# Cutting each 129-position sequence 65 + 64 for the values and the turned keys of a linear-attention phase, in place of 128 positions and a gathered last row

## The chip, the cores and the metric

The kernel runs on one core of a Trainium2 chip. The metric is the device time in microseconds (us) of one execution of the whole program. Times and counts below come from a profile of one execution of the kernel before the change, and from three timed runs of it.

## The reference, cut to what matters

The program is a vision tower of four levels on 64 sequences of 129 positions and 64 channels, all in 32-bit floats. The change lies in the attention part of level 1, which has four layers. One layer is:

```
h = layernorm(x, g1, b1)
q, k, v = h @ Wq, h @ Wk, h @ Wv            # 8 heads of 8 channels
q = softmax(q, over the 8 channels) / sqrt(8)
k = softmax(k, over the 129 positions)
ctx = einsum('bhnd,bhne->bhde', k, v)       # a sum over the 129 positions n
x = x + einsum('bhnd,bhde->bhne', q, ctx) @ Wo + bo
```

Level 1 goes on with a norm and an MLP of the same layer, and the three other levels stand before and behind it. None of them is touched.

## The kernel before

A tile of activations has 128 partitions: two sequences of 64 channels, one in each half of the partitions. So there are 32 pairs of sequences (`PAIRS`), each 129 columns wide (`SEQ`). `linear_attention_phase` (L2151) works on three pairs at a time, a *trio*: 11 trios per layer, of which the last has two pairs, and four layers.

Each engine has its own queue, written out by hand as a loop over stages `s`, so that an engine works on several trios in one stage. TensorE's queue in stage `s` is: `turn_keys(s-1)`, `attend(s-3)`, `keys(s)`, `context(s-2)`, `queries(s)`, `project(s-4)`, `turn_queries(s-2)`, `values(s)` (L2305 to L2321). ScalarE's is `copy_keys(s-1)`, `copy_mixed(s-3)`, `exp_keys(s)`, `exp_queries(s)`, `copy_values(s)` (L2365 to L2373). VectorE and GpSimd do the rest of the two softmaxes, the mask on the context, and the last addition. The queues meet by semaphores alone, and each queue is strictly in order as written.

The context is a sum over positions, so keys and values must have the positions on their partitions. There are 128 partitions and 129 positions. The values come out of their matmul that way: `values` uses 128 columns of `hn` as the stationary operand (the weights) and streams the 128 columns of `wv`. The keys come out the other way round, because their softmax runs along positions, so `turn_keys` transposes `exp(k)` with TensorE against an identity: one transpose for each pair, of positions 0 to 127, and one more for position 128 of the three pairs at once, three weight columns wide. Position 128 of the values is computed ahead of the loop for all 32 pairs by one matmul (L2304), copied to `v_row` by ScalarE, and laid out by three DMAs into `v_ends` (3 partitions, zero outside each pair's own block; GpSimd zeroes it in the first layer only). `context(t)` then starts with two matmuls on 3 partitions and 192 columns, one per half (L2267), and adds for each pair and half one matmul on 128 partitions and 64 columns (L2272).

A matmul in 32-bit floats is executed as two passes, each with its own load of weights, and the trace has a record for each; a transpose is one pass. The number of moving columns of a pass, rows of weights (its partitions, K) and columns of weights (M) stand in a row as `K*M KxN`: `128*64 128x64` is K = 128, M = 64 and 64 moving columns.

The values have a PSUM tile of their own (`v_ps`), and so have the turned keys (`ek_ps`): `values(t)` waits for the copy of the values of trio t-1, and `turn_keys(t)` for the exponentials of trio t and the copy of the turned keys of trio t-1.

Of the kernel before, what the change touches and what calls it, by code (L numbers as in the profile page):

```python
# [19 lines left out]
P = 128  # L20
D = 64
# [2126 lines left out]
TRIOS = -(-PAIRS // TRIO)  # L2148


def linear_attention_phase(tower, hn, acc, maps, out_bias, v_ends, fresh):  # L2151
# [5 lines left out]
    trio_rows = [len(range(j, PAIRS, TRIO)) for j in range(TRIO)]  # L2157
    with phase(tower) as ph:
# [9 lines left out]
        vt = [ph.sb(f"vt{r}", [P, TRIO, P]) for r in three]  # L2168
        ek_t = [ph.sb(f"ek_t{r}", [P, TRIO + 1, P]) for r in two]
        v_row = ph.sb("v_row", [PAIRS, P])  # L2170
# [4 lines left out]
        v_ps, ek_ps = ph.ps("v"), ph.ps("ek")  # L2175
        ends_made, ends_copied, ends_cleared = [ph.counts(1) for _ in range(3)]
        ends_landed = ph.counts(16 * TRIO)
# [3 lines left out]
        v_made, v_copied, ek_turned, ek_copied = [ph.counts(TRIOS) for _ in range(4)]  # L2181
# [32 lines left out]
        def lasts(buf):  # L2214
            return buf[:].rearrange("p (j t) -> p j t", t=SEQ)[:, :, P]

# [3 lines left out]
        with nc.Block() as block:  # L2220
            @block.tensor
            def _(pe):
# [16 lines left out]
                def values(t):  # L2239
                    if t >= 1:  # L2240
                        pe.wait_ge(v_copied.sem, v_copied.at(t))
                    for j in range(pairs[t]):
                        at = first(t) + j * SEQ
                        mm = pe.matmul(v_ps[:, j * P:(j + 1) * P], hn[:, at:at + P], wv[:], start=True, stop=True)
                    mm.then_inc(v_made.sem, 1)

                def turn_keys(t):
                    pe.wait_ge(k_exped.sem, k_exped.at(t + 1))
                    if t >= 1:
                        pe.wait_ge(ek_copied.sem, ek_copied.at(t))  # L2250
                    else:
                        pe.transpose(ek_ps[:, TRIO * P:BANK], tower.ident[:], tower.ident[:])
                    for j in range(pairs[t]):
                        pe.transpose(ek_ps[:, j * P:(j + 1) * P], ek[t % 2][:, j, 0:P], tower.ident[:])
                    pe.transpose(ek_ps[0:pairs[t], TRIO * P:BANK], ek[t % 2][:, 0:pairs[t], P],
                                 tower.ident[:]).then_inc(ek_turned.sem, 1)

                def context(t):
                    pe.wait_ge(ek_copied.sem, ek_copied.at(t + 1))
                    pe.wait_ge(v_copied.sem, v_copied.at(t + 1))  # L2260
                    if t >= 1:
                        pe.wait_ge(ctx_ready.sem, ctx_ready.at(t))
                    else:
                        pe.wait_ge(ends_landed.sem, ends_landed.at(16 * TRIO))
                    n = pairs[t]
                    for g in two:
                        pe.matmul(c_ps[half(g), 0:n * D].rearrange("p (j e) -> p j e", e=D),  # L2267
                                  ek_t[t % 2][0:n, TRIO, half(g)], v_ends[0:n, t, 0:n, half(g)],
                                  start=True, stop=False)
                    for j in range(n):  # L2270
                        for g in two:
                            mm = pe.matmul(c_ps[half(g), j * D:(j + 1) * D], ek_t[t % 2][:, j, half(g)],  # L2272
                                           vt[t % 3][:, j, half(g)], start=False, stop=j == n - 1)
                    mm.then_inc(ctx_made.sem, 1)
# [197 lines left out]
        if not fresh:  # L2472
            ends_cleared.total = 0
# [1436 lines left out]
```

## Time and profile before

| | |
|---|---|
| median of 3 timed runs | 3340.73 us (3340.31 to 3340.78) |
| time of the profiled execution | 3340.73 us |
| its span, first to last instruction of the program | 3338.9 us |
| TensorE, matmuls | busy 3045.4 us, 91% of the span |
| VectorE, ScalarE, GpSimd | 64%, 53% and 35% |
| mean granted TensorE clock | 0.967 of full speed |

The span is 1.8 us shorter than the execution, and the time of the profiled execution is the median itself. Busy shares are means over a program of many stages, so they don't say what bounds the stage of the change; the rows below do. Busy time of TensorE counts overlapping passes once, and the end of each pass is modelled.

### The profile page before, as it was taken

The page shows a single profiled execution, that of the slowest core. Times are in us where ns is not written, and L with a number is a line of the kernel's source. Part 1 is how long each engine was busy: PE and PEld are TensorE (multiplying, and loading weights), DVE is VectorE, ACT ScalarE, POOL GpSimd, SP SyncE. Part 2 cuts the span into 40 slices and gives each one's busy share as a digit, 9 for nine tenths or more (in the row PEclk, how much of TensorE's full clock was granted, in tenths as well). Part 3 has the DMA queues.
Part 4 walks back from the last instruction along what each step waited for, and adds up shares of the span by engine and source line. Part 5 has one row for each costly group of instructions (what it writes and reads, how often), then busy time and mean ns, then how long its engine had stood idle before and what let it go on. Part 6 is the DMA issues. An engine that isn't in the chain of part 4 may idle for free. (4 is left out here: it accounts for less than half of the span.)

```text
span 3338.9 us, 60593 instructions
## 1 busy us (share of the span) xinstructions
PE 3045.4 (91%) x22307; PEld 1885.5 (56%) x22307; DVE 2144.7 (64%) x4177; ACT 1768.1 (53%) x3895; POOL 1174.2 (35%) x1167
## 2 busy tenths in 40 slices
PE   7999989999999999989888889996799999989999
PEld 6999857446465554357455533334466566655444
DVE  7999745016364553358568544445899999965777
ACT  1323245665756566556525433334566666655666
POOL 4666511001010011027257322223677777750000
PEclk9999989999999999999999999997899999999999
DMA  2000000000000000000000032210100000003776
GB/s 88 15 20 11 1 19 12 1 7 2 7 4 4 4 5 6 2 7 2 9 1 1 25 65 56 56 33 16 25 12 5 4 5 5 4 16 37 72 67 65
DMA packets 75645, 66.40 MB, mean 20 GB/s; under 512 B 20502, under 2 KB 70840, under 8 KB 74936
## 3 DMA queue, kind: packets, MB, share of 16 engines
q1 hardware_dynamic: 75352, 62.52, 11.0%
q8 instruction: 181, 2.97, 0.4%
q14 instruction: 112, 0.92, 0.1%
HBM read 55.58 MB, written 2.51 MB: 17 GB/s over the span
## 5 line engine op out<-in xcount | busy, mean ns | idle before, releaser
L707 ACT ACTIVATE p_hidden<-p_hid_ps,net_bias 128x344 f32<-128x344 f32 x816 | 382.7, 549 | 230.5 <-PE p_hid_ps L654 171.4
L680 PE MATMUL p_y_ps<-p_hidden,net_down 128*64 128x344 f32 x1632 | 287.8, 466 | 2.1 <-DVE p_hidden L756 1.9
L654 PE MATMUL p_hid_ps<-xn,net_up 64*128 64x344 f32 x1248 | 242.3, 490 | 8.1 <-PEq L316 4.6
L2785 DVE TENSOR_TENSOR p_hid<-p_silu,p_pair_ps 128x344 f32<-128x344 f32 x288 | 134.7, 509 | 172.9 <-PE p_pair_ps L2734 95.1
L756 DVE TENSOR_TENSOR p_hidden<-p_hidden,p_row 128x344 f32<-128x344 f32 x384 | 175.3, 513 | 78.3 <-ACT p_hidden L707 45.1
L2766 ACT ACTIVATE p_silu<-p_pair_ps 128x344 f32<-128x344 f32 x288 | 116.0, 454 | 201.3 <-PE p_pair_ps L2723 201.3
L1919 POOL TENSOR_TENSOR p_rot<-p_rot,p_cross 128x512 f32<-128x512 f32 x128 | 160.4, 1275 | 126.5 <-DVE p_cross L2074 126.5
L2470 POOL TENSOR_TENSOR p_qt<-p_qt,p_q_sum 97x512 f32<-97x512 f32 (+1 forms) x44 | 46.4, 1054 | 445.3 <-DVE p_q_sum L2413 445.3
L680 PEld LDWEIGHTS p_y_ps<-p_hidden,net_down 128*64 128x64 f32 x1632 | 103.7, 136 | 160.3 <-issue 49.5
L1932 POOL TENSOR_TENSOR p_prob<-p_prob,p_total 128x1024 f32<-128x1024 f32 (+1 forms) x128 | 185.5, 1470 | 12.4 <-DVE p_total L2100 12.4
L2712 POOL TENSOR_TENSOR p_weighted<-routed_hn,p_row 128x344 f32<-128x344 f32 x96 | 88.9, 946 | 262.0 <-PE p_pair_ps L2739 206.5
L654 PEld LDWEIGHTS p_hid_ps<-xn,net_up 64*128 64x128 f32 x1248 | 106.3, 190 | 128.6 <-ACT p_hidden L707 77.0
L1160 POOL TENSOR_TENSOR p_prob<-p_prob,p_total 128x516 f32<-128x516 f32 (+1 forms) x128 | 130.9, 1044 | 84.9 <-DVE p_total L1282 84.9
L154 PE MATMUL p_var_ps<-p_square,average 128*128 128x344 f32 x360 | 141.1, 477 | 3.7 <-ACT p_square L174 3.6
L1926 POOL TENSOR_TENSOR p_rot<-p_rot,p_root 128x1024 f32<-128x1024 f32 x64 | 121.7, 1902 | 38.7 <-ACT p_root L1970 38.4
L2097 DVE TENSOR_REDUCE p_total<-p_prob 128x8 f32<-128x1024 f32 (+1 forms) x128 | 115.6, 945 | 21.6 <-ACT p_prob L1988 21.6
L1799 PE MATMUL p_early_ps<-shared_keys,p_q_t 64*128 64x64 f32 x1024 | 128.6, 266 | 0.0
L1799 PE MATMUL p_late_ps<-shared_keys,p_q_t 64*128 64x128 f32 x1024 | 128.3, 272 | 0.0
L1799 PEld LDWEIGHTS p_late_ps<-shared_keys,p_q_t 64*128 64x128 f32 x1024 | 126.2, 189 | 0.0
L1799 PEld LDWEIGHTS p_early_ps<-shared_keys,p_q_t 64*128 64x128 f32 x1024 | 125.7, 190 | 0.0
L2943 PE MATMUL p_c_ps<-p_in,p_crossed 128*128 128x128 f32 (+1 forms) x768 | 125.7, 286 | 0.0
L174 ACT ACTIVATE p_square<-p_centered_ps 128x344 f32<-128x344 f32 x168 | 75.8, 451 | 82.4 <-PE p_centered_ps L147 80.5
(475 smaller groups left out, 7978.2 us busy)
## 6 DMA issues: line engine op xcount, KB each, us to landing
p_row<-gated_rows SPq DMA_DIRECT2D x192, 86.0 KB, 2.9
p_row<-mark_rows SPq DMA_DIRECT2D x192, 86.0 KB, 10.6
tok_x<-in_tok_x SPq DMA_DIRECT2D x11, 384.0 KB, 3.1
out<-h SPq DMA_DIRECT2D x12, 172.0 KB, 3.4
shared_value_pairs<-shared_values SPq DMA_DIRECT2D x16, 128.0 KB, 2.5
p_swapped<-xn SPq DMA_DIRECT2D x64, 32.0 KB, 1.9
p_x<-in_tok_x SPq DMA_DIRECT2D x5, 384.0 KB, 3.1
p_kinds<-in_tok_c3w SPq DMA_DIRECT2D x1, 1280.0 KB
```

The lines of the kernel that those rows point to most:

```text
L154: pe.matmul(var_ps[t % banks][:, 0:TILE], tower.average[:], square[t % ring][:], start=True, stop=True).then_inc(var_ready.sem, 1)
L654: mm = pe.matmul(hid_ps[k % ring][:, 0:TILE], w_up[half(g), n, :], x[half(g), cols(t)], start=True, stop=not experts or by_rows)
L680: mm = pe.matmul(y_ps[u][half(g), 0:TILE], w_down[:, n, :], hid[k % hidden_ring][:], start=n == 0, stop=last and not experts)
L707: act.activation(hid[k % hidden_ring][:], hid_ps[k % ring][:, 0:TILE], func, bias=b_up[:, n:n + 1]).then_inc(act_done.sem, 1)
L756: dve.tensor_tensor(hid[k % hidden_ring][:], hid[k % hidden_ring][:], row[x % row_ring][:, g, :], ALU.mult).then_inc(masked.sem, 1)
L1160: pool.tensor_tensor(p[:], p[:], total[(j - 1) % 2][:, g, :, None] .to_broadcast([P, HEADS, seen]), ALU.mult).then_inc(scaled.sem, 1)
L1799: return pe.matmul(ps[:, c * wide:(c + 1) * wide], q, keys_t[half(p), b, 0:wide], start=False, stop=i == 3)
L1919: pool.tensor_tensor(a[:, :, s, :], a[:, :, s, :], x[:, :, 1 - s, :], ALU.add).then_inc(added.sem, 1)
L1926: pool.tensor_tensor(r, r, root[n % ring_q][:, :, None].to_broadcast([P, Q_HEADS, D]), ALU.mult).then_inc(normed.sem, 1)
L1932: pool.tensor_tensor(p[:], p[:], total[n % 2][:, ty, :, None].to_broadcast([P, MS, wide]), ALU.mult).then_inc(scaled.sem, 1)
L2785: dve.tensor_tensor(hid[n % ring_h][g][:], silu[n % 2][g][:], c_of(n, g)[:, 0:TILE], ALU.mult).then_inc(hid_ready.sem, 1)
L2943: pe.matmul(sides[:, :, side, :].rearrange("p n (b i) -> p n b i", i=half_rows), weights, shifted(group, y, s), start=False, stop=closes[0 ...
```

## The change

`CUTS` cuts the 129 positions of each sequence in 0 to 64 (65 positions) and 65 to 128 (64 positions). Each cut has its own PSUM tile, `t_ps[0]` and `t_ps[1]`, that values and turned keys use in turn; the count of PSUM tiles stays at eight.

- `values(t)` makes for each cut a matmul per pair: six matmuls for a trio in place of three, of 65 or 64 weight columns. Each cut waits until ScalarE has copied the turned keys of trio t-1 out of its tile.
- `turn_keys(t)` makes for each cut a transpose per pair: six in place of four. Each cut waits until ScalarE has copied the values of the same trio t out of its tile.
- `context(t)` makes for each pair, cut and half one matmul: 12 on 65 or 64 partitions, in place of 2 on 3 partitions and 6 on 128.
- `copy_keys` and `copy_values` are two copies each in place of one.
- The matmul ahead of the loop, the copy to `v_row`, the three DMAs and the memset of `v_ends` are gone.

```
@@ -2146,15 +2146,15 @@
 GROUP = 8
 TRIO = 3
 TRIOS = -(-PAIRS // TRIO)
-
-
-def linear_attention_phase(tower, hn, acc, maps, out_bias, v_ends, fresh):
+CUTS = ((0, 65), (65, SEQ))
+
+
+def linear_attention_phase(tower, hn, acc, maps, out_bias):
...
-        vt = [ph.sb(f"vt{r}", [P, TRIO, P]) for r in three]
-        ek_t = [ph.sb(f"ek_t{r}", [P, TRIO + 1, P]) for r in two]
-        v_row = ph.sb("v_row", [PAIRS, P])
+        vt = [ph.sb(f"vt{r}", [65, 2, TRIO, P]) for r in three]
+        ek_t = [ph.sb(f"ek_t{r}", [65, 2, TRIO, P]) for r in two]
         ctx = [ph.sb(f"ctx{r}", [P, TRIO, D]) for r in two]
...
-        v_ps, ek_ps = ph.ps("v"), ph.ps("ek")
-        ends_made, ends_copied, ends_cleared = [ph.counts(1) for _ in range(3)]
-        ends_landed = ph.counts(16 * TRIO)
+        t_ps = [ph.ps(f"t{c}") for c in two]
...
-        v_made, v_copied, ek_turned, ek_copied = [ph.counts(TRIOS) for _ in range(4)]
+        v_made, v_copied, ek_turned, ek_copied = [ph.counts(2 * TRIOS) for _ in range(4)]
...
@@ -2237,40 +2231,34 @@
                     mm.then_inc(qt_made.sem, 1)
 
                 def values(t):
-                    if t >= 1:
-                        pe.wait_ge(v_copied.sem, v_copied.at(t))
-                    for j in range(pairs[t]):
-                        at = first(t) + j * SEQ
-                        mm = pe.matmul(v_ps[:, j * P:(j + 1) * P], hn[:, at:at + P], wv[:], start=True, stop=True)
-                    mm.then_inc(v_made.sem, 1)
+                    for c, (a, b) in enumerate(CUTS):
+                        if t >= 1:
+                            pe.wait_ge(ek_copied.sem, ek_copied.at(2 * t - 1 + c))
+                        for j in range(pairs[t]):
+                            at = first(t) + j * SEQ
+                            mm = pe.matmul(t_ps[c][0:b - a, j * P:(j + 1) * P], hn[:, at + a:at + b], wv[:],
+                                           start=True, stop=True)
+                        mm.then_inc(v_made.sem, 1)
 
                 def turn_keys(t):
                     pe.wait_ge(k_exped.sem, k_exped.at(t + 1))
-                    if t >= 1:
-                        pe.wait_ge(ek_copied.sem, ek_copied.at(t))
-                    else:
-                        pe.transpose(ek_ps[:, TRIO * P:BANK], tower.ident[:], tower.ident[:])
-                    for j in range(pairs[t]):
-                        pe.transpose(ek_ps[:, j * P:(j + 1) * P], ek[t % 2][:, j, 0:P], tower.ident[:])
-                    pe.transpose(ek_ps[0:pairs[t], TRIO * P:BANK], ek[t % 2][:, 0:pairs[t], P],
-                                 tower.ident[:]).then_inc(ek_turned.sem, 1)
+                    for c, (a, b) in enumerate(CUTS):
+                        pe.wait_ge(v_copied.sem, v_copied.at(2 * t + 1 + c))
+                        for j in range(pairs[t]):
+                            mm = pe.transpose(t_ps[c][0:b - a, j * P:(j + 1) * P], ek[t % 2][:, j, a:b],
+                                              tower.ident[:])
+                        mm.then_inc(ek_turned.sem, 1)
 
                 def context(t):
-                    pe.wait_ge(ek_copied.sem, ek_copied.at(t + 1))
-                    pe.wait_ge(v_copied.sem, v_copied.at(t + 1))
+                    pe.wait_ge(ek_copied.sem, ek_copied.at(2 * t + 2))
+                    pe.wait_ge(v_copied.sem, v_copied.at(2 * t + 2))
                     if t >= 1:
                         pe.wait_ge(ctx_ready.sem, ctx_ready.at(t))
-                    else:
-                        pe.wait_ge(ends_landed.sem, ends_landed.at(16 * TRIO))
-                    n = pairs[t]
-                    for g in two:
-                        pe.matmul(c_ps[half(g), 0:n * D].rearrange("p (j e) -> p j e", e=D),
-                                  ek_t[t % 2][0:n, TRIO, half(g)], v_ends[0:n, t, 0:n, half(g)],
-                                  start=True, stop=False)
-                    for j in range(n):
-                        for g in two:
-                            mm = pe.matmul(c_ps[half(g), j * D:(j + 1) * D], ek_t[t % 2][:, j, half(g)],
-                                           vt[t % 3][:, j, half(g)], start=False, stop=j == n - 1)
+                    for j in range(pairs[t]):
+                        for c, (a, b) in enumerate(CUTS):
+                            for g in two:
+                                mm = pe.matmul(c_ps[half(g), j * D:(j + 1) * D], ek_t[t % 2][0:b - a, c, j, half(g)],
+                                               vt[t % 3][0:b - a, c, j, half(g)], start=c == 0, stop=c == 1)
                     mm.then_inc(ctx_made.sem, 1)
...
-                pe.matmul(y_ps[0:PAIRS, 0:P], lasts(hn), wv[:], start=True, stop=True).then_inc(ends_made.sem, 1)
...
             @block.scalar
             def _(act):
                 def copy_keys(t):
-                    act.wait_ge(ek_turned.sem, ek_turned.at(t + 1))
-                    if t >= 2:
-                        act.wait_ge(ctx_made.sem, ctx_made.at(t - 1))
-                    act.activation(ek_t[t % 2][:], ek_ps[:].rearrange("p (j n) -> p j n", n=P),
-                                   ACT.Copy).then_inc(ek_copied.sem, 1)
+                    for c, (a, b) in enumerate(CUTS):
+                        act.wait_ge(ek_turned.sem, ek_turned.at(2 * t + 1 + c))
+                        if t >= 2:
+                            act.wait_ge(ctx_made.sem, ctx_made.at(t - 1))
+                        act.activation(ek_t[t % 2][0:b - a, c, 0:pairs[t], :],
+                                       t_ps[c][0:b - a, 0:pairs[t] * P].rearrange("p (j n) -> p j n", n=P),
+                                       ACT.Copy).then_inc(ek_copied.sem, 1)
 
                 def copy_values(t):
-                    act.wait_ge(v_made.sem, v_made.at(t + 1))
-                    if t >= 3:
-                        act.wait_ge(ctx_made.sem, ctx_made.at(t - 2))
-                    act.activation(vt[t % 3][:, 0:pairs[t], :],
-                                   v_ps[:, 0:pairs[t] * P].rearrange("p (j n) -> p j n", n=P),
-                                   ACT.Copy).then_inc(v_copied.sem, 1)
+                    for c, (a, b) in enumerate(CUTS):
+                        act.wait_ge(v_made.sem, v_made.at(2 * t + 1 + c))
+                        if t >= 3:
+                            act.wait_ge(ctx_made.sem, ctx_made.at(t - 2))
+                        act.activation(vt[t % 3][0:b - a, c, 0:pairs[t], :],
+                                       t_ps[c][0:b - a, 0:pairs[t] * P].rearrange("p (j n) -> p j n", n=P),
+                                       ACT.Copy).then_inc(v_copied.sem, 1)
...
-                        act.wait_ge(ek_turned.sem, ek_turned.at(t - 1))
+                        act.wait_ge(ek_turned.sem, ek_turned.at(2 * t - 2))
...
-                act.wait_ge(ends_made.sem, ends_made.at(1))
-                act.activation(v_row[:], y_ps[0:PAIRS, 0:P], ACT.Copy).then_inc(ends_copied.sem, 1)
...
-            @block.sync
-            def _(sp):
-                sp.wait_ge(ends_copied.sem, ends_copied.at(1))
-                if fresh:
-                    sp.wait_ge(ends_cleared.sem, ends_cleared.at(1))
-                for j in range(TRIO):
-                    sp.dma_start(v_ends[j:j + 1, 0:trio_rows[j], j, :],
-                                 v_row[j:PAIRS:TRIO, :]).then_inc(ends_landed.sem, 16)
-
             @block.gpsimd
             def _(pool):
-                if fresh:
-                    pool.memset(v_ends[:], 0.0).then_inc(ends_cleared.sem, 1)
                 for t in range(TRIOS):
...
```

## Rows read from the trace of the kernel before

**Rows 1.** Span and mean granted clock of the core.

```profile
core 0: 3338.9 us, clock 0.967
```

**Rows 2.** Busy time by engine: one trio, then the phase's first layer; clock behind them.

```profile
794.80:800.60 5.80, 5.80 (x56) 4.18 (x54) 4.48 (x10) 3.15 (x11) 1.07 (x1) 1.00 0.00 0
769.00:837.00 68.00, 62.81 (x581) 45.44 (x581) 48.37 (x100) 34.16 (x109) 15.20 (x12) 1.00 0.01 2
```

**Rows 3.** Timeline of TensorE's matmuls, one period: start, length (both us), line, operands.

```profile
796.62 1.11 PE L2235 MATMUL p_qt_ps<-lin_wq,lin_hn 128*97 128x128 f32 x8
797.58 0.81 PE L2301 MATMUL p_y_ps<-p_at,lin_wo 128*128 128x387 f32 x2
798.23 0.50 PE L2282 MATMUL p_q_ps<-ident,p_qt 97*128 97x97 f32 x4
798.57 0.86 PE L2244 MATMUL p_v_ps<-lin_wv,lin_hn 128*128 128x128 f32 x6
799.26 0.49 PE L2254 MATMUL p_ek_ps<-ident,p_ek 128*128 128x128 f32 x3
799.59 0.27 PE L2255 MATMUL p_ek_ps<-ident,p_ek 128*3 128x128 f32 x1
799.79 0.88 PE L2293 MATMUL p_at_ps<-p_q,p_ctx 64*64 64x129 f32 x12
800.60 0.92 PE L2226 MATMUL p_k_ps<-lin_hn,lin_wk 128*128 128x387 f32 x2
801.45 0.54 PE L2267 MATMUL p_c_ps<-lin_v_ends,p_ek_t 3*64 3x192 f32 x4
801.92 0.57 PE L2272 MATMUL p_c_ps<-p_vt,p_ek_t 128*64 128x64 f32 x12
802.42 0.35 PE L2235 MATMUL p_qt_ps<-lin_wq,lin_hn 128*97 128x128 f32 x1
```

**Rows 4.** Timeline of TensorE in short windows, where K or M changes.

```profile
801.66 0.33 PE L2267 MATMUL p_c_ps<-lin_v_ends,p_ek_t 3*64 3x192 f32 x2
801.92 0.28 PE L2272 MATMUL p_c_ps<-p_vt,p_ek_t 128*64 128x64 f32 x2
...
2101.27 0.81 PE L2739 MATMUL p_pair_ps<-p_weighted,gated_w_rest 64*64 64x344 f32 x8
2102.01 0.51 PE L2749 MATMUL p_y_ps<-p_hid,gated_w 128*64 128x344 f32 x2
...
2102.01 0.80 PE L2749 MATMUL p_y_ps<-p_hid,gated_w 128*64 128x344 f32 x4
```

**Rows 5.** Timeline of ScalarE behind the queries of 802.42.

```profile
805.02 0.63 ACT L2353 ACTIVATE p_qt<-p_qt 97x512 f32<-97x512 f32 x1 [1.71 <-DVE p_qt L2400]
805.56 0.47 ACT L2336 ACTIVATE p_vt<-p_v_ps 128x384 f32<-128x384 f32 x1
805.93 0.59 ACT L2329 ACTIVATE p_ek_t<-p_ek_ps 128x512 f32<-128x512 f32 x1
806.51 0.49 ACT L2360 ACTIVATE p_at<-p_at_ps 128x387 f32<-128x387 f32 x1
```

**Rows 6.** Timeline of the first layer's start: ScalarE, then TensorE.

```profile
776.79 0.20 ACT L2346 ACTIVATION_READ_ACCUMULATOR p_ek<-p_k_ps,p_low 128x1 f32 x1
...
769.84 0.40 PE L2304 MATMUL p_y_ps<-lin_wv,lin_hn 128*32 128x128 f32 x2 [0.91 <-PEq L134]
770.17 0.59 PE L2226 MATMUL p_k_ps<-lin_hn,lin_wk 128*128 128x387 f32 x1
...
777.05 0.55 PE L2254 MATMUL p_ek_ps<-ident,p_ek 128*128 128x128 f32 x3 [1.15 <-ACT p_ek L2346]
...
778.29 0.54 PE L2267 MATMUL p_c_ps<-lin_v_ends,p_ek_t 3*64 3x192 f32 x4
```

**Rows 7.** Timeline of TensorE in two norm phases, the same four passes in each.

```profile
748.99 1.40 PE L147 MATMUL p_centered_ps<-xn,center 128*128 128x344 f32 x4 [1.09 <-PEq L134]
...
1273.64 2.09 PE L147 MATMUL p_centered_ps<-xn,center 128*128 128x344 f32 x4 [0.84 <-PEq L2220]
```

More of the change, by code:

```diff
@@ L2156, in linear_attention_phase @@
     most = 97
-    trio_rows = [len(range(j, PAIRS, TRIO)) for j in range(TRIO)]
     with phase(tower) as ph:
@@ L2212, in per_group @@
             return buf[t % 2][0:rows, 0:n], buf[t % 2][0:rows, 0:n, None].to_broadcast([rows, n, GROUP])
-        def lasts(buf):
-            return buf[:].rearrange("p (j t) -> p j t", t=SEQ)[:, :, P]
         def by_pair(ap, t):
@@ L2471, in _ @@
                         q_scaled.sem, 1)
-        if not fresh:
-            ends_cleared.total = 0
 def linear_tower(tower, nc, h, x, column):
@@ L2480, in linear_tower @@
         hn = stack.enter_context(nc.sbuf_tensor("lin_hn", [P, COLS], F32))
-        v_ends = stack.enter_context(nc.sbuf_tensor("lin_v_ends", [TRIO, TRIOS, TRIO, P], F32))
         with ExitStack() as inner:
@@ L2488, in linear_tower @@
                 norm_phase(tower, x, hn, 1e-5, gamma=column(f"L1_g1{l}"), beta=column(f"L1_b1{l}"), loads=maps.loads)
-                linear_attention_phase(tower, hn, x, maps, column(f"L1_bo{l}"), v_ends, l == 0)
+                linear_attention_phase(tower, hn, x, maps, column(f"L1_bo{l}"))
             with ExitStack() as layer:
```

## The prediction, made before the change had run

> **What bounds the kernel now.** I read first the span and the clock [rows 1]: the program has long stages in a row, so what the change is worth is read from its own stage. Next the busy time by engine in one trio, and in the first of the four attention phases [rows 2]. In the steady part TensorE is busy 5.80 of 5.80 us, with VectorE at 4.48 and ScalarE at 3.15, and the clock is granted in full. TensorE has no idle time there, so anything added to its queue lengthens the period, and anything removed shortens it. Last the timeline of one period [rows 3]: from the queries at 796.62 to the next at 802.42 is 5.80 us. Where one group's last pass ends and the next group's last pass ends gives the price of each group, with its waits and changeovers: project 0.66, turn_queries 0.34, values 0.70, turn_keys 0.43, attend 0.81, keys 0.85, the 3-row matmuls of context 0.47, its other matmuls 0.50, queries 1.04. They add up to 5.80.
>
> **What a pass costs.** Three 128-column transposes start at 799.26 and the fourth at 799.59 [rows 3], so a pass of 128 moving columns costs 0.11. The fourth has three weight columns where the others have 128, and from the end of the third, 799.75, to its own, 799.86, is 0.11 as well. So the price goes by moving columns, and a narrower weight operand saves nothing. In context the two halves write to different partitions and run side by side: the first two passes end at 802.20 [rows 4], all 12 at 802.49 [rows 3], so five more couples took 0.29, 0.058 a couple of 64 columns.
>
> **What a changeover costs.** Where K or M goes to another size class, a gap opens. The last 3-row pass ends at 801.99 and the first couple on 128 rows at 802.20 [rows 4]: 0.21, of which 0.06 is the couple itself, so 0.15 for the changeover. At 2102 only K changes, 64 to 128, with M at 64: from 2102.08 to 2102.52 is 0.44, the next couple of the same kind takes 0.29 (0.80 less 0.51), again 0.15 [rows 4]. But project (M = 128) behind queries (M = 97) takes 0.66 for its 774 columns, which is just their price at 0.11 per 128; values (K = 128) behind turn_queries (K = 97) take 0.70 for six passes, 0.04 over the price; and the transpose with M = 3 shows no gap at all [rows 3]. So I take 65 to 128 as one class, and transposes as always in the full one.
>
> **The change part by part**, for a full trio:
>
> - *values*. Twelve passes of 128 moving columns for six: 6 × 0.11 = +0.66. The second cut has 64 weight columns, another class than the 65 of the first: +0.15. All three pairs of the second cut write partitions 0 to 63, so they can't run side by side. 0.70 becomes 1.51.
> - *turn_keys*. Six passes for four, +0.22, and a changeover back to the full class, +0.15: 0.81 for 0.43, before any wait.
> - *context*. Six visits (three pairs, two cuts), each two couples of 64 columns, 0.116, and K changes between 65 (class of 128) and 64 at each visit: 6 × (0.15 + 0.116) = 1.60 for 0.97, so +0.63. This is the one cost that nothing in the diff's counts of operations shows. Bounds for the changeovers inside: 0 if K alone didn't matter (then 0.85 for 0.97), 0.15 by the row at 2102, and I take the row.
> - These make +1.82, a period of 7.62.
> - *The new wait*. `values(t)` is the last group of a stage and `turn_keys(t)` the first of the next, so they are neighbours in the queue, and now the second waits for ScalarE's copies of the first. The copies stand behind exp_queries(t) on ScalarE, and that behind VectorE's q_lowered. Let E be the end of queries, 803.53 (802.42 + 1.11). In the rows exp_queries starts at 805.02, released by VectorE's subtraction (L2400), and copy_values at 805.56 = E + 2.03 [rows 5]. A copy of 384 columns takes 0.47, and the next may start 0.37 later. First cut: its values are made at about E + 1.70, the copy runs from E + 2.03 to E + 2.50. Second cut: TensorE ends it at E + 0.66 + 0.34 + 1.51 = E + 2.51; ScalarE sees that 0.05 later (attend ends at 800.67 [rows 3], a period on at 806.47, and its copy starts at 806.51 [rows 5]), copies to E + 3.03. From ScalarE's end to TensorE's restart is 0.06, and three transposes then take 0.55 (776.99, 777.05, 777.60 [rows 6]). So turn_keys ends at E + 3.64; without a wait it would be E + 3.32, and before it was E + 2.13. The wait costs 0.32 in each trio. Behind it in the queue stand attend, keys, context and queries, so the whole loop moves: nothing covers it. Bounds: 0 from below (ScalarE faster than its row), and 0.32 + 0.37 from above, if ScalarE is late by one more exp_queries (0.54, 805.02 to 805.56).
> - *Copies on ScalarE*: two of 0.47 for one of 0.47, and two of 0.47 for one of 0.59. It has 2.65 us idle in a period [rows 2]; nothing but the wait above comes of it. The copy of turned keys is needed a stage later. Copies on 65 partitions I take at the time of 128: 97 partitions and 512 columns cost 0.63 where 128 and 512 cost 0.59 [rows 5].
> - *VectorE and GpSimd*: untouched, and with a longer period idler.
> - *What goes*: the matmul ahead of the loop, 769.84 to 770.17, −0.33 a layer, on the path [rows 6]. The copy to v_row, the DMAs and the memset lie beside other work: context(0) starts at 778.29 right behind keys, with no idle time ahead of it [rows 6], so nothing waited for the DMAs, and dropping them gives nothing.
>
> Sum: 1.82 + 0.32 = +2.14 for a full trio. With the last trio at two thirds, a layer has 10.67: +22.8. Less 0.33, and less 0.5 for the start, where TensorE idles 1.15 ahead of the second turn_keys [rows 6] and can take part of the added passes (between 0 and 1.15; the middle): +22.0 a layer, +88 for four. On 3340.7 (the profiled execution is the median itself) that is **3428 us**.
>
> **The Trainium skill on one of these steps.** At 2102 the columns of the weights stay at 64 and only the rows double, and 0.15 is lost [rows 4]. "TensorEngine Tiling (Array Packing)", Key Properties, has a mode told apart by rows as well as by columns, and says that a change of mode, not of tile alone, drains the engine. It speaks against rival 1 below, which I would otherwise give 15 in 100. By rule and row the sum is +88; with changes of K free it would be +56.
>
> **The rivals.**
>
> 1. *A change of K alone is free inside context.* Then five changeovers go, −0.75 a trio, −32 us: 3396. For it: nothing in this phase has 64 and 128 rows next to each other. Against: the row at 2102, another phase but the same engine. 8 in 100.
> 2. *ScalarE is later than its row.* The copies of the first cut wait for one instruction more, because VectorE's share of the loop stretches with the rest: +0.37 a trio, +16 us: 3444. For it: the copies end a chain of five hand-overs, each of which I took from another state of the queues. Against: every engine but TensorE idles more than before. 8 in 100.
> 3. *Passes of the second cut of values run side by side.* Its weights have 64 columns, as in context, where couples do so. Then it is made 3 × 0.11 sooner, at E + 2.18; the copies follow one another, the second from E + 2.40 to E + 2.87; turn_keys ends at E + 3.48, −0.16 a trio, −7 us: 3421. Against: the couples in context write different partitions [rows 4], and the three pairs here the same ones. 3 in 100. The same page, Theoretical Speedup, offers up to twice the rate where the weight operand has 64 columns or fewer; read on this cut, that is this rival.
> 4. *The clock falls.* TensorE now waits and changes over more. The same four passes took 1.40 in one norm phase and 2.09 just behind the fourth attention phase [rows 7]. If all of TensorE's steady work in the four phases went at half speed, its 7.62 would be 15.2, and the total +88 + 42.7 × 7.6 = +412, 3753. Against: with six changeovers a period the clock stood at 1.00, and over a whole phase with its idle ends too [rows 2]. 3 in 100 for more than 20 us.
> 5. *Not slower.* What could pay for 88 us? The removed 3-row matmuls give at most 0.47 × 42.7 = 20 us, and they are in the sum. The one pool that is large enough is the clock elsewhere: 3.3% of 3339 us [rows 1], 110 us of full-speed work. Every later stage moves, and with it where the clock drops. It decides if four fifths of what the drops cost vanish; they stand in other stages, whose waits stay as they are. 1 in 100.
>
> **How the numbers follow.** The forecast's case has the remaining 77 in 100, with its own error: ±0.3 a trio on the wait and the changeovers, ±13 us, so 3415 to 3441. The range takes in rivals 1, 2 and 3: 3396 to 3446; with what the forecast's own error leaves out, some 15 in 100 lie outside. A change of 0.2%, 6.7 us, is about what a measurement of this kernel can tell from none. Only rival 5 reaches that side, half of it on each of "faster" and "same": faster 0.01, same 0.01, slower 0.98.
>
> **What the changed profile would show.** Period of a trio 7.9 us (5.80 before). Values as 12 passes, 1.5 us from the end of turn_queries. A gap ahead of the second cut's transposes, released by ScalarE's copy of values, with some 0.3 us lost. Context as six visits, 1.6 us. If context takes 0.85, rival 1 holds; if turn_keys ends later than 3.7 behind queries, rival 2; if the clock reads under 0.97 in the phase, rival 4. I would be wrong if the passes of 64 or 65 weight columns were cheaper than those of 128, or if the start and end of each phase, of which I worked out little, took more than a trio's share.

## The result: slower by 2.6%, and the profile after

| | before | after |
|---|---|---|
| median | 3340.52 us (3339.65 to 3340.78, 4 runs) | 3425.82 us (3423.56 to 3431.12, 4 runs) |
| profiled execution | 3340.73 us | 3423.85 us |
| its span | 3338.9 us | 3422.1 us |

The ratio after to before is 1.0257, its 95% interval 1.0241 to 1.0273: +85.3 us, where +88 had been forecast. The new span and clock, the counterpart of [rows 1]:

```profile
core 0: 3422.1 us, clock 0.969
```

Next, busy time by engine, over one period of a trio and over the first of the four attention phases (start and end, length, busy us and count of PE, PEld, DVE, ACT, POOL, then the granted clock). They answer to [rows 2].

```profile
797.93:805.75 7.82, 7.63 (x74) 5.49 (x70) 4.48 (x9) 4.00 (x13) 1.07 (x1) 1.00 0.01 3
770.00:860.00 90.00, 81.82 (x749) 59.28 (x749) 49.01 (x99) 42.58 (x130) 11.59 (x11) 1.00 0.00 1
```

TensorE had no idle time in a period of 5.80 before; it is now idle for 7.82 − 7.63 = 0.19. VectorE's 4.48 is to the hundredth what it was. The clock is granted in full. TensorE's timeline of that period (start, length, line, shapes, and in brackets the idle time before it and who ended it) answers to [rows 3]:

```profile
797.93 1.11 PE L2229 MATMUL p_qt_ps<-lin_wq,lin_hn 128*97 128x128 f32 x8
798.89 0.82 PE L2289 MATMUL p_y_ps<-p_at,lin_wo 128*128 128x387 f32 x2
799.54 0.50 PE L2270 MATMUL p_q_ps<-ident,p_qt 97*128 97x97 f32 x4
799.87 1.62 PE L2239 MATMUL p_t_ps<-lin_wv,lin_hn 128*65 128x128 f32 x12
801.68 0.90 PE L2248 MATMUL p_t_ps<-ident,p_ek 128*65 128x128 f32 x6 [0.19 <-ACT p_vt L2326]
802.52 0.88 PE L2281 MATMUL p_at_ps<-p_q,p_ctx 64*64 64x129 f32 x12
803.33 0.92 PE L2220 MATMUL p_k_ps<-lin_hn,lin_wk 128*128 128x387 f32 x2
804.17 1.65 PE L2260 MATMUL p_c_ps<-p_vt,p_ek_t 65*64 65x64 f32 x24
805.75 1.11 PE L2229 MATMUL p_qt_ps<-lin_wq,lin_hn 128*97 128x128 f32 x8
```

Read from end to end (start plus length of one row less that of the row before), as the prediction did:

| group | before | forecast | after |
|---|---|---|---|
| project | 0.66 | 0.66 | 0.67 |
| turn_queries | 0.34 | 0.34 | 0.33 |
| values | 0.70 | 1.51 | 1.45 |
| turn_keys, with its wait | 0.43 | 0.81 + 0.32 | 1.09 |
| attend | 0.81 | 0.81 | 0.82 |
| keys | 0.85 | 0.85 | 0.85 |
| context | 0.97 | 1.60 | 1.57 |
| queries | 1.04 | 1.04 | 1.04 |
| period | 5.80 | 7.94 | 7.82 |

ScalarE in the same period, the counterpart of [rows 5]:

```profile
800.54 0.63 ACT L2343 ACTIVATE p_qt<-p_qt 97x512 f32<-97x512 f32 x1 [2.32 <-DVE p_qt L2388]
801.07 0.94 ACT L2326 ACTIVATE p_vt<-p_t_ps 65x384 f32<-65x384 f32 x2
802.24 0.87 ACT L2317 ACTIVATE p_ek_t<-p_t_ps 65x384 f32<-65x384 f32 x2 [0.22 <-PE p_t_ps L2248]
803.44 0.49 ACT L2350 ACTIVATE p_at<-p_at_ps 128x387 f32<-128x387 f32 x1 [0.34 <-PE p_at_ps L2281]
```

Queries end at 797.93 + 1.11 = 799.04, and the first copy of values starts 2.03 behind that, to the hundredth the figure of the prediction. The two copies are done at 802.01, and turn_keys, whose second half waits for the second, at 802.58, 3.54 behind queries (3.64 forecast). The idle time shows at another place than forecast: 0.19 ahead of the first half, released by the first copy, and not ahead of the second, where the six transposes lose only 0.08 (0.90 here, 0.82 in experiment 3, which has no wait).

The start of a layer, the counterpart of [rows 6]:

```profile
770.01 0.89 PE L2220 MATMUL p_k_ps<-lin_hn,lin_wk 128*128 128x387 f32 x2 [0.92 <-PEq L134]
...
771.60 1.62 PE L2239 MATMUL p_t_ps<-lin_wv,lin_hn 128*65 128x128 f32 x12
774.40 0.84 PE L2248 MATMUL p_t_ps<-ident,p_ek 128*65 128x128 f32 x6 [1.18 <-ACT p_vt L2326]
...
779.41 0.84 PE L2248 MATMUL p_t_ps<-ident,p_ek 128*65 128x128 f32 x6 [1.18 <-ACT p_vt L2326]
...
860.09 1.39 PE L147 MATMUL p_centered_ps<-xn,center 128*128 128x344 f32 x4 [0.84 <-PEq L2214]
```

The wait for the copy of values is 1.18 in the first two stages; in the next two it is 0.84 and 0.85 (turn_keys at 786.16 and 793.92), and then the 0.19 of the steady part. From the layer's first matmul to the first of the next norm (L147) are 90.08 us here, 69.00 before. This length is the yardstick for all that follows; the four layers together:

| | four attention phases | a layer |
|---|---|---|
| before | 276.0 us | 69.0 |
| after | 364.2 (three of 90.1, one of 93.9) | 91.0; 90.1 without the drop of the clock |

The 93.9 is the second layer, in which the granted clock fell for a while:

```profile
946.00:1029.40 83.40, 77.53 (x693) 54.73 (x692) 42.56 (x87) 36.14 (x109) 10.30 (x10) 0.93 0.01 1
```

So the phases account for +88.2 of the +83.1 between the two profiled executions: 4 × 21.1 = 84.4 from the change, 3.8 from that drop, and some −5 from stages that the change doesn't touch. Of these, the stretch behind the fourth attention phase is 6.6 shorter and the one between the second and the third 1.5 longer; both hold drops of the clock, which fell otherwise in the two executions.

### The profile page after: what moved, and what is told of

The parts are those of the page before. It is cut to its first block and busy times, and to the rows that moved or that the text cites. A ratio compares the mean times of both kernels' runs of the same rounds, so it can differ in the third digit from the quotient of the medians.

```text
span 3422.1 us, 62042 instructions
## 1 busy us (share of the span) xinstructions
PE 3107.2 (91%) x22950; PEld 1935.5 (57%) x22971; DVE 2148.8 (63%) x4177; ACT 1799.2 (53%) x3979; POOL 1170.2 (34%) x1166
```

## The experiments

Each kernel ran on the same chip as the kernel before, whose median on that chip is given beside it; experiments 1 to 4, 5 to 8 and 9 to 11 had a chip each. "Phases" is the sum of the four attention phases in the profiled execution.

**1 to 4: parts of the change mended, one by one.** In `e1_k_padded` both cuts of context use 65 rows; row 64 of the second cut is zero, so that the sums stay the same. No change of K is left inside context.

```
+                for buf in (*ek_t, *vt):
+                    pool.memset(buf[64:65, 1, :, :], 0.0).then_inc(padded.sem, 1)
...
-                                mm = pe.matmul(..., ek_t[t % 2][0:b - a, c, j, half(g)], vt[t % 3][0:b - a, c, j, half(g)], ...)
+                                mm = pe.matmul(..., ek_t[t % 2][:, c, j, half(g)], vt[t % 3][:, c, j, half(g)], ...)
```

> The changed kernel, with the second cut's tiles padded to 65 partitions (a row of zeros, set once a layer), so that all 24 passes of context run on K = 65. Theory (each change of K between 65 and 64 costs 0.15): five of context's six changeovers go, context takes 0.83 to 0.85 us in place of 1.57, the period falls from 7.82 to 7.08, and the time by 0.74 x 42.7 = 32 us, 3394. Rival (a change of K alone is free, and context's 1.57 is the price of 24 short passes): context and the time stay, 3426.

`e2_k_m_padded` adds the same for the weight columns of values: the second cut also takes 65, so M stays in one class.

```
+                            m = b - a if t * TRIO + j == PAIRS - 1 else 65
-                            mm = pe.matmul(t_ps[c][0:b - a, j * P:(j + 1) * P], hn[:, at + a:at + b], wv[:],
+                            mm = pe.matmul(t_ps[c][0:m, j * P:(j + 1) * P], hn[:, at + a:at + a + m], wv[:],
```

> As the kernel with K padded, and the second cut of values also made with 65 weight columns (the 65th is a neighbour's position, met by a row of zeros in the turned keys), but for the last pair of a layer. Theory (a change of M between 65 and 64 costs 0.15 and lies on the path, since ScalarE's copy of the second cut waits for it): values 1.31 to 1.36 us in place of 1.45, 0.11 to 0.15 x 42.7 = 5 to 6 us less than with K alone padded, some 3388. Rival (the wait for the copies hides it): no difference to K alone padded, 3394.

`e3_values_early` is the change with another order: TensorE makes values right behind queries, ScalarE copies them ahead of exp_queries.

```
                     if s < TRIOS:
                         queries(s)
+                        values(s)
...
-                    if s < TRIOS:
-                        values(s)
...
                         exp_keys(s)
-                        exp_queries(s)
                         copy_values(s)
+                        exp_queries(s)
```

> The changed kernel with values(s) moved in TensorE's queue from the end of the stage to right behind queries(s), and copy_values(s) in ScalarE's queue ahead of exp_queries(s). The work is the same. Theory (turn_keys waits 0.28 us in each trio for the copies of values): turn_keys takes 0.66 from the end of turn_queries, the period falls from 7.82 to about 7.57, one changeover being 0.05 dearer in its new place, and the time by 10 to 12 us, 3415. Rival (the gap ahead of the transposes is the changeover alone, and waiting costs nothing): within 3 us of 3426. Second rival (exp_queries, now behind the copies, starts 0.4 later and becomes the bound): at or above 3426.

`e4_all_mended` has all three edits.

> Padding of K and M and the early values together. What is left of the change is the added passes: values 6 x 0.11, turned keys 2 x 0.11, context 0.85 in place of 0.97. Theory (the terms add up): period 5.80 + 0.66 + 0.22 - 0.12 = 6.56, +0.76 x 42.7 = 32 us less 4 x 0.7 for start and end, so 3370. Rival (a term I haven't named holds part of the 85 us): above 3380. Rival (narrow passes are cheaper once the waits are gone): below 3360.

| | median (range, runs), us | before | ratio, 95% interval | period | phases |
|---|---|---|---|---|---|
| after | 3425.82 (3423.56 to 3431.12, 4) | 3340.52 | 1.0257, 1.0241 to 1.0273 | 7.82 | 360.3 at the full clock |
| e1 | 3422.61 (3387.29 to 3423.72, 4) | 3340.19 | 1.0214, 1.0147 to 1.0282 | 7.08 | 329.3 |
| e2 | 3387.46 (3383.93 to 3415.74, 4) | 3340.19 | 1.0153, 1.0091 to 1.0215 | 7.04 | 327.9 |
| e3 | 3423.04 (3405.90 to 3441.70, 4) | 3340.19 | 1.0242, 1.0171 to 1.0314 | 7.69 | 344.8 |
| e4 | 3361.54 (3358.90 to 3394.94, 10) | 3340.19 | 1.0074, 1.0044 to 1.0103 | 6.62 | 302.7 |

In e1, context reads so on TensorE's timeline (keys, then context):

```profile
801.67 0.92 PE L2221 MATMUL p_k_ps<-lin_hn,lin_wk 128*128 128x387 f32 x2
802.52 0.92 PE L2263 MATMUL p_c_ps<-p_vt,p_ek_t 65*64 65x64 f32 x24
```

24 passes from 802.59 to 803.44 are 0.85, for 1.57 in the changed kernel (804.25 to 805.82). Inside the period the only difference is that 64 rows have become 65, and it is worth 0.72 a trio, 31.0 us in the phases: five changeovers of 0.144. That decides against the prediction's rival 1. That the median fell by 3 us only is another matter, to which experiments 9 and 10 come.

e2 took the changeover out of values, too, and won 1.4 us in the phases of the 6.4 that 0.15 a trio would be. The next two groups, in e1 and in e2:

```profile
798.21 1.62 PE L2240 MATMUL p_t_ps<-lin_wv,lin_hn 128*65 128x128 f32 x12
800.03 0.90 PE L2249 MATMUL p_t_ps<-ident,p_ek 128*65 128x128 f32 x6 [0.19 <-ACT p_vt L2329]
```

```profile
805.43 1.48 PE L2241 MATMUL p_t_ps<-lin_wv,lin_hn 128*65 128x128 f32 x12
807.24 0.84 PE L2250 MATMUL p_t_ps<-ident,p_ek 128*65 128x128 f32 x6 [0.34 <-ACT p_vt L2330]
```

Values is 0.14 shorter, the wait behind it 0.15 longer. The wait ends when ScalarE has copied, and ScalarE starts to copy 2.03 behind queries, whatever TensorE did meanwhile. So the changeovers of values and turn_keys and the wait are not terms that add up: each covers the other.

e3 shows the wait by itself. Its period:

```profile
801.64 1.11 PE L2229 MATMUL p_qt_ps<-lin_wq,lin_hn 128*97 128x128 f32 x8
802.59 1.62 PE L2239 MATMUL p_t_ps<-lin_wv,lin_hn 128*65 128x128 f32 x12
804.13 0.92 PE L2289 MATMUL p_y_ps<-p_at,lin_wo 128*128 128x387 f32 x2
804.89 0.50 PE L2270 MATMUL p_q_ps<-ident,p_qt 97*128 97x97 f32 x4
805.23 0.82 PE L2248 MATMUL p_t_ps<-ident,p_ek 128*65 128x128 f32 x6
806.09 0.88 PE L2281 MATMUL p_at_ps<-p_q,p_ctx 64*64 64x129 f32 x12
```

No row has a bracket. Turn_keys fell from 1.09 to 0.66 (805.39 to 806.05), but project rose from 0.67 to 0.84, since the changeover behind values now falls on it, and attend from 0.82 to 0.92: turn_queries now stands just ahead of turn_keys, and VectorE's product of the turned queries, which attend reads, ends only at 805.99. The period is 0.13 shorter, where 0.25 had been expected with 0.05 allowed for the changeover and nothing for attend. That is 5.5 us in 42.7 trios; the phases got 15.5 us shorter. The other 10 us are in the first stages of each layer: the first four periods are 4.08, 5.88, 7.04 and 6.99, for 5.01, 6.67, 7.76 and 7.76 in the changed kernel.

e4 leaves twelve passes for six and six for four, and context without the 3-row matmuls. Its period is 6.62, +0.82 over before: values +0.62, turn_keys +0.22, attend +0.12, context −0.12. The phases are 26.7 us longer than before's. That is what the cut costs when nothing else goes with it: passes cost by their moving columns, and there are more of them. (The sum expected beforehand had a period of 6.56 and 3370 us; attend's 0.12 was not in it, and the medians differ by 21.4.) The separate gains of e1, e3 and of e2 over e1, 31.0, 15.5 and 1.4, make 48; together they gave 57.6. With the wait gone, both changeovers that the narrow second cut brings count in full: against e3, values falls from 1.45 to 1.31 and project from 0.84 to 0.65, together 0.33 a trio or 14 us where e2 got 1.4. That is 3 more than the sum lacks; where the 3 went isn't traced.

**5: do passes with 64 weight columns run side by side?** `e5_values_64_64` is the kernel *before*, in which each matmul of values is two, of 64 weight columns each, to the partitions 0 to 63 and 64 to 127.

```
-                        mm = pe.matmul(v_ps[:, j * P:(j + 1) * P], hn[:, at:at + P], wv[:], start=True, stop=True)
+                        for g in two:
+                            mm = pe.matmul(v_ps[half(g), j * P:(j + 1) * P], hn[:, at + D * g:at + D * g + D], wv[:],
+                                           start=True, stop=True)
```

> The kernel before, with values alone changed: the 128 weight columns of each pair cut into 64 and 64, written to partitions 0 to 63 and 64 to 127 of the same PSUM tile. Twelve passes of 128 moving columns for six, as in the change, but neighbours write different partitions. Theory (narrow passes run side by side only where their output partitions differ, and a change of M costs 0.15): values takes 0.70 + 0.15, turn_keys 0.43 + 0.15, the four attention phases 276.0 + 0.30 x 42.7 = 289 us. Rival (a pass of 128 moving columns costs 0.11 whatever stands beside it): 0.96 a trio, 317 us. Second rival (the second half's pass is free and there is no changeover either): 276.

```profile
798.53 0.50 PE L2284 MATMUL p_q_ps<-ident,p_qt 97*128 97x97 f32 x4
798.96 0.88 PE L2245 MATMUL p_v_ps<-lin_wv,lin_hn 128*64 128x128 f32 x12
```

Twelve passes of 128 columns, and values takes 0.81 (799.03 to 799.84) for the 0.70 of six: the couples do run side by side, and the difference is a changeover. Turn_keys behind it has the changeover back, 0.59 for 0.43. The period is 6.06, +0.26 where 0.30 was expected, and the phases +7.2 us, not the +41 of passes one after another. By the period they would be +11; the rest is hidden in the waits of the first stages. The time was 3373.99 (3348.12 to 3379.44, 7 runs) beside 3339.99, ratio 1.0069 (1.0036 to 1.0101). In the changed kernel the same kind of pass, of 64 columns, costs 0.11 as ever; what differs is that all three pairs of its second cut write to partitions 0 to 63.

**6 to 8: the other way round, take changeovers out of the kernel before.** `e6_last_row_k128` lets the 3-row matmuls of context run on all 128 rows, the rest of them zero. `e8_order_only` puts attend behind keys, ahead of context, whose M is 64 like its own, so that TensorE goes from the full class to M = 64 once less in a period. `e7_k128_and_order` has both.

```
-                                  ek_t[t % 2][0:n, TRIO, half(g)], v_ends[0:n, t, 0:n, half(g)],
+                                  ek_t[t % 2][:, TRIO, half(g)], v_ends[:, t, 0:n, half(g)],
```

```
+                    if s < TRIOS:
+                        keys(s)
                     if 3 <= s < TRIOS + 3:
                         attend(s - 3)
-                    if s < TRIOS:
-                        keys(s)
```

> The kernel before, with the two matmuls of context on the gathered last positions read over all 128 partitions (v_ends is zero outside its three) in place of three. Theory (the changeover from 3 to 128 rows goes, a pass costs the same on 3 rows and on 128): 0.15 a trio, the four phases 276.0 - 6.3 = 269.7 us, the time 3334. Rival (no changeover inside context; its 0.97 are the passes): 276.0, 3340.

> As the last-row kernel, and attend(s-3) moved in TensorE's queue from ahead of keys(s) to behind it, next to context(s-2), whose passes are also of 64 weight columns. Theory (changeovers: full to 64x64 0.14, to 128x64 0.15, to full 0.17, in place of 0.14, 0.20, 0.14, 0.15, 0.17): 0.34 a trio less than before, the four phases 276.0 - 14.5 = 261.5 us, the time 3326. Rival (attend, later by the length of keys, makes ScalarE's copy_mixed late, and exp_keys behind it, so that turn_keys waits): the gain of the order, 8 us, is lost or turns into a loss, at or above 269.

> The kernel before with the order alone changed, attend(s-3) behind keys(s). Theory: 0.19 a trio less, the four phases 276.0 - 8 = 268 us. Rival (attend's lateness costs as much as the changeovers give): 276 or above.

| | median (range, runs), us | before | ratio, 95% interval | period | phases |
|---|---|---|---|---|---|
| e6 | 3363.55 (3326.41 to 3367.70, 12) | 3339.99 | 1.0048, 1.0019 to 1.0077 | 5.65 | 269.6 (−6.4) |
| e7 | 3318.70 (3317.37 to 3319.65, 6) | 3339.99 | 0.9927, 0.9902 to 0.9953 | 5.46 | 258.3 (−17.7) |
| e8 | 3324.67 (3322.13 to 3327.35, 10) | 3339.99 | 0.9940, 0.9916 to 0.9965 | 5.60 | 264.7 (−11.3) |

Context in e6, the counterpart of the two context rows in [rows 3]:

```profile
793.13 0.55 PE L2267 MATMUL p_c_ps<-lin_v_ends,p_ek_t 128*64 128x192 f32 x4
793.51 0.52 PE L2272 MATMUL p_c_ps<-p_vt,p_ek_t 128*64 128x64 f32 x12
```

From the end of keys, 792.28 + 0.92 = 793.20, to the end of context, 794.03, are 0.83, and it was 0.97: one changeover of 0.14 less, though 3 rows became 128. The phases gained 6.4 us, the 6.3 expected. And yet ten of its twelve runs took 3361 to 3368 us, over 20 *more* than the kernel before; the other two took 3326 and 3328.

**9 and 10: where the time of e1 and e6 went.** Behind the four layers, level 1 has one more MLP, and ahead of it the kernel before fills TensorE's idle time with matmuls whose result nobody reads (L2606, `for _ in range(44)`; the trace holds 43 or all 44 of them). The rows of e1 around it, filler and first matmul of the MLP, and a window over the MLP:

```profile
1412.44 9.67 PE L2586 MATMUL p_idle_ps<-banish,ones 128*128 128x512 bf16 x43
1425.71 1.52 PE L654 MATMUL p_hid_ps<-xn,net_up 64*128 64x344 f32 x4 [3.60 <-PEq L2564]
```

```profile
1425.00:1507.00 82.00, 81.29 (x216) 27.63 (x216) 12.02 (x22) 29.00 (x61) 0.00 (x0) 0.50 0.00 1
```

The fillers end, TensorE has no matmul for 3.60 us, and then it runs at 0.50 for 82 us, though it is busy 81.29 of them. The same place in before (filler's gap, low stretch, rest of the MLP):

```profile
1370.00:1373.20 3.20, 0.00 (x0) 0.00 (x0) 0.00 (x0) 0.00 (x0) 0.00 (x0) 1.00 0.05 10
1373.20:1383.40 10.20, 10.09 (x26) 3.98 (x28) 0.00 (x0) 4.53 (x10) 0.00 (x0) 0.50 0.00 0
1383.40:1450.00 66.60, 63.50 (x292) 29.71 (x289) 24.68 (x53) 43.80 (x96) 1.59 (x4) 1.00 0.03 8
```

The gap is the same (3.58 on the timeline), and the clock is back after 10.2 us. From the MLP's first matmul to the next norm's first, it is 49.6 us (before) or 50.7 (after, e2, e4), or else 83.0 (e1, e3, e5, e6), with nothing between. The 33 explain why e1 and e6 don't show their gain. They also fit the two levels of time in e1, e3, e5 and e6 (e6: 3363 and 3327), though none of these four was profiled at its lower level: the mean granted clock of their timed runs is 0.958 to 0.961 at the upper level and 0.967 to 0.971 at the lower. The levels lie 26 (e5) to 36 us apart. The kernel before has them as well: 12 of its 62 runs beside the experiments took 3366 to 3371 us at a clock of 0.959 to 0.961, and all others at most 3348. e2 and e4 have one upper run each (3415.74 and 3394.94). So the median and the ratio of a kernel whose runs are mixed are not the price of its edit. The test: 56 fillers instead of 44, to narrow the gap. `e9_k128_idle56` is e6 with that, `e10_k_padded_idle56` e1 with that.

```
-            for _ in range(44):
+            for _ in range(56):
```

> The last-row kernel, whose time was mostly near 3363 and twice near 3327 with the same four phases of 269.6 us, and 56 in place of 44 filler matmuls (L2606) at the end of the router phase of level 1, ahead of the MLP in which the clock stood at half for its whole length. Theory (the clock falls in the 3.6 us without matmuls between the fillers and the MLP, and then sometimes stays low though TensorE is busy): 12 more fillers leave under 1.2 us, the clock doesn't fall there, no run near 3363, all at or below 3327, likely 3322. Rival (the fall comes from the work itself, the fillers being of another kind): the two levels, near 3327 and 3363, stay.

> The changed kernel with K padded, which ran near 3387 once and near 3423 three times, with 56 fillers. Theory: the same four phases, 329.3 us, and all runs near 3382 to 3387, that is 32 us and more below the changed kernel, as the phases say. Rival: both levels stay.

```profile
1353.16 12.26 PE L2606 MATMUL p_idle_ps<-banish,ones 128*128 128x512 bf16 x56
1366.41 0.85 PE L654 MATMUL p_hid_ps<-xn,net_up 64*128 64x344 f32 x4 [0.98 <-PEq L2584]
```

That is e9: a gap of 0.98, and the first four passes take 0.85, not 1.52. The MLP is 44.9 us long, in both kernels. e9 took 3328.40 (3323.80 to 3331.90, 12 runs, none near 3363; at or below 3327 had been expected), ratio to before's 3344.91 0.9934 (0.9910 to 0.9959). Of the kernel before's 23 runs beside it, 8 are at the upper level; the other 15 have a median of 3342.5. Under that e9 is by 14.1, where phases (6.4) and MLP (49.6 − 44.9 = 4.7) make 11.1. e10 took 3389.69 (3383.34 to 3391.26, 4 runs, none near 3423), ratio 1.0114 (1.0071 to 1.0157). So without the trap, padding K is worth about what the phases say: e10 is 47 us above the 3342.5, where the changed kernel was 85 above before, and of these 38 us 31.0 are the phases and 50.7 − 44.9 = 5.8 the MLP.

**11: all that paid, on the kernel before.** `e11_best` is e7 with 56 fillers.

> The last row on 128 partitions, attend next to context, and 56 fillers. Theory: the four phases stay at 258.3 us, the clock doesn't fall ahead of the MLP, which gave 10 to 14 us at half speed even in the good runs, so 5 to 7 us less than 3318.7: 3312 to 3314. Rival (the fillers only move the fall into the MLP or lengthen the phase): 3319 or above.

3313.63 us (3308.74 to 3349.74, 12 runs) beside 3344.91, ratio 0.9899 (0.9869 to 0.9930), and 3.3% under the median of the changed kernel. The ratio counts before's eight upper runs; against the median of its other 15 the gain is 28.9 us, 0.9%. Phases 258.3 and MLP 44.9 are 22.4 us less than before's. The two profiled spans differ by 29.1: of the further 6.7, 3.0 lie ahead of the first attention phase (which starts at 766.79 for 769.84) and the rest between and behind the phases, all in stages with the same work, where the clock's drops fell otherwise (up to 766.5 the granted clock is 0.97 before and 0.98 here). Eleven of the runs lie from 3308.7 to 3319.8; the twelfth, at 3349.7, had a clock of 0.960 where the profile has 0.972. Whether that is the same trap at a gap of 1.0, or another place, is open: no profile caught it.

## Why the prediction came out right

**Direction, size and place** were right: +85.3 us measured, +88 forecast, all of it in the four attention phases and of the kinds named. By its steps:

- *What bounds the stage.* TensorE without idle time, so that every added pass counts: it held. The passes of e4, with all else mended, cost 26.7 us.
- *Values* 1.51, measured 1.45. *Turn_keys* 0.81 + 0.32, measured 1.09, and the first copy starts at the forecast 2.03 behind queries. Of the 0.06 of values, 0.01 is the changeover (1.45 less the 1.31 of e2, 0.14 for 0.15) and the rest the passes, twelve of which take 1.31 where 0.70 and 0.66 had been added up. The second copy hangs on the end of these passes, so the 0.06 come off the end of turn_keys too; its last three transposes, 0.55 with their start in the forecast, took 0.52. That makes 3.54 behind queries for 3.64. The sign named for it, a gap ahead of the second cut's transposes, was wrong: the gap is ahead of the first cut's.
- *The sum treated passes, changeovers and wait as terms of their own.* For the change as it stands that is right. For what mending one would give back it is not: taking out the changeover of values gave 1.4 us (e2), as ScalarE's copies set the end by then. One step further in the chain would have shown it: ScalarE can't start before 2.03 behind queries, and two copies (0.37 to the start of the second, 0.47 for it), 0.06 and the last three transposes (0.55) then make 3.48, at which e2 stands, 0.06 below the 3.54.
- *Context* 1.60, measured 1.57, and e1 shows the changeovers to be the cause: 0.144 each for 64 against 65 rows with M at 64. This is the largest single cost that a mend took away, 31 of the 84 us. The Trainium skill ("TensorEngine Tiling (Array Packing)", Key Properties) says that a change of mode, not of tile alone, drains the engine; the rows of e1 agree, 0.72 a trio.
- *Passes of 64 weight columns.* Rival 3 had the second cut's run side by side, and was ruled out because they write the same partitions. Right: values took 1.45, and e5 shows both halves of the reason, since passes as narrow as those do pair up where their partitions differ (12 for 0.81). The same page's Theoretical Speedup offers up to twice the rate for 64 or fewer: e5 comes near it, and the changed kernel gets none of it.
- *Start and end of a layer.* 0.5 had been taken off because TensorE idles there. By the period 10.67 × 2.02 − 0.33 = 21.2, measured 21.1: only 0.1 was hidden. This term failed. The prediction saw the idle time that the kernel before has in its first stages and not that the new wait is longer there than in the steady part, 1.18 twice and 0.84 and 0.85, against the 0.32 forecast for every trio: in the first two stages project and turn_queries are still missing, in the next two project alone is, between queries and values, and TensorE is there earlier ahead of ScalarE. e3 and e4, without that wait, do hide 2.6 and 1.8 a layer (10.67 × 1.89 − 0.33 = 19.8 for 17.2; 10.67 × 0.82 − 0.33 = 8.4 for 6.7).
- *The clock.* Full in the steady part, as forecast. Outside the rivals' reckoning: it fell for a while in one of the four phases (+3.8) and gave back some 5 elsewhere. Both together are smaller than the 6.7 us taken as a limit. But the experiments show that one stage that the change doesn't touch can add 33 us. The prediction gave the clock 3 in 100 for more than 20 us and reasoned from the attention phases alone, while 12 of 62 runs of the kernel before itself are at the upper level, and 10 of 12 of e6. That the changed kernel kept the short form of that MLP was luck. As a reason against rival 4, the prediction also counts six changeovers in a period of the kernel before; its rows show five.

So the forecast's 88 are 84.4 in the phases by two errors that partly cancel: −5.1 for a period 0.12 too long (42.7 × 0.12), +1.6 for a start credited with 0.4 a layer too much. The clock made 83.1 of it in the two profiled executions, and the medians differ by 85.3. That the phases come to +88.2, the forecast to a fifth of a microsecond, is chance: 3.8 of it are the clock's.

## What to carry to other kernels

Before cutting a matmul at 64 or 65, look at the size classes of K and M of what stands around it in TensorE's queue: here each change of class cost some 0.14 us, and padding 64 rows with one of zeros, or moving a group next to its like, took it away for nothing. Where a wait stood behind the changeover, as behind values, taking it away gave 1.4 us and not 6.4: look at what ends the next wait first. A cost per pass goes by moving columns, so a cut of the weight operand doubles it unless the two parts write different partitions. And where experiments differ by less than a per cent, compare the stage by its own length and look at the clock of all other stages before the total is believed.

## What the runs showed that was not expected

- After the same gap of 3.6 us without a matmul the clock came back after 10 us in before, after 14 in e2, and in e1, e3, e5 and e6 not for 82, with TensorE 99% busy. With the gap at 1.0 us it didn't fall there at all in three profiles, and none of the 16 runs of e9 and e10 was at an upper level, while 8 of 23 of the kernel before on the same chip were. What picks the short or the long form wasn't settled; the same kernel shows both from run to run. "TensorE: Matmul & The Clock Gate", HAM oscillation, of the Trainium skill says that idle gaps throttle the clock: the fall itself agrees.
- 3 rows cost more than 128, where what follows is of another class: 0.97 against 0.83 for context (before, e6).
- Attend behind keys is worth 11.3 us of phases (e8) where 8 were expected: 0.20 of a period are 8.5, and the rest lies in the third and fourth periods of a layer (4.96 and 4.95 for 5.81 and 5.76), where attend had waited for VectorE, as in e7 (0.34 a period are 14.5, measured 17.7).
